# Score masks ahead of the products of both passes, and score banks in two alternating sets of three

**Trace summary.** One profiled execution on the slowest core, in us unless ns is written; L12 is line 12 of the kernel. 1 busy time (PEld: TensorE's weight loads), 2 busy tenths in 40 slices (PEclk: granted clock), 3 DMA queues, 4 the chain that ended last, 5 costly groups with the idle time before them and its releaser, 6 DMA issues.

```text
span 1312.8 us, 25609 instructions
## 1 busy us (share of the span) xinstructions
PE 1207.6 (92%) x8264; PEld 1000.3 (76%) x8264; DVE 732.1 (56%) x1512; ACT 486.5 (37%) x988; POOL 696.6 (53%) x984
## 2 busy tenths in 40 slices
PE   3799999999999999978999999999999999999950
PEld 3466666666666666568899999999999999999950
DVE  5777787878777876665334433343433334333554
ACT  2145454545454545533333323333322333322310
POOL 4234335353535351577567655576665566752675
PEclk9599999999999999989999999999999999999985
DMA  5776745454545455441321121131211222101366
GB/s 135 208 235 178 228 103 169 101 165 103 165 102 163 104 151 110 149 150 44 113 65 59 57 70 65 64 104 57 66 61 62 94 77 66 56 29 34 103 206 234
DMA packets 83100, 147.85 MB, mean 113 GB/s; under 512 B 9647, under 2 KB 60728, under 8 KB 78910
## 3 DMA queue, kind: packets, MB, share of 16 engines
q1 hardware_dynamic: 65344, 111.37, 29.7%
q0 software_dynamic: 7936, 26.60, 5.9%
q10 hardware_dynamic: 9728, 8.67, 2.1%
HBM read 93.05 MB, written 53.61 MB: 112 GB/s over the span
## 4 chain that ended last, share of the span: by engine, by line
PE 48%; POOL 1%; DVE 1%; issue 1%; DMA 0%; POOLq 0%; DVEq 0%
PE ps L77 47%; PE ps L1266 1%; DVE raw L1429 1%; POOL wf_hi L1546 1%; POOL wg_hi L1546 1%; DMA wg_hi<-slot_outputs,slot_all 0%; POOLq L1574 0%; POOL wp_lo L1546 0%; DVE al L1419 0%; DVE ah L1410 0%; DVE xl L1334 0%; DVEq L1574 0%; POOLq L1546 0%; DVE o_sb L1444 0%; DVE gated L1457 0%
## 5 line engine op out<-in xcount | busy, mean ns | idle before, releaser
L1493 POOL TENSOR_TENSOR al<-hid,ah 128x384 fp32r<-128x384 f32 (+1 forms) x176 | 187.4, 1065 | 232.7 <-DVE ah L1410 232.7
L1362 ACT ACTIVATE fc<-ps,b_fc 128x384 f32<-128x384 f32 (+1 forms) x192 | 115.6, 602 | 451.1 <-PE ps L77 451.1
L1457 DVE SCALAR_TENSOR_TENSOR gated<-ps,b_gate,fc 128x384 f32<-128x384 f32 (+1 forms) x192 | 123.4, 642 | 236.9 <-PE ps L77 226.4
L796 DVE TENSOR_REDUCE mx<-ps 128x2 f32<-128x256 f32 (+3 forms) x256 | 205.7, 818 | 39.0 <-PE ps L411 37.5
L411 PE MATMUL ps<-kst,qst 65*128 65x256 f32 (+2 forms) x512 | 149.8, 376 | 0.0
L579 ACT ACTIVATE probs<-ps 128x512 f32<-128x512 f32 (+1 forms) x256 | 125.3, 542 | 60.8 <-PE ps L437 59.8
L1444 DVE TENSOR_TENSOR o_sb<-ps,b_proj 128x256 f32<-128x256 f32 x80 | 33.9, 424 | 176.5 <-PE ps L77 176.5
L571 ACT ACTIVATE probs<-ps 128x256 f32<-128x256 f32 (+1 forms) x128 | 62.6, 490 | 151.6 <-PE ps L428 151.1
L937 POOL TENSOR_TENSOR rope_c<-qk_b,rope_table 128x512 f32<-128x512 f32 x32 | 42.6, 1330 | 128.1 <-ACT qk_b L607 128.0
L77 PE MATMUL ps<-xl,wg_hi 128*128 128x384 f32 (+1 forms) x384 | 103.1, 350 | 1.7 <-issue 1.7
L437 PE MATMUL ps<-qst,kst 66*128 66x512 f32 (+1 forms) x256 | 103.5, 448 | 0.0
(11 more groups left out here) (181 smaller groups left out, 2540.0 us busy)
## 6 DMA issues: line engine op xcount, KB each, us to landing
qk_parts<-hilo SPq DMA_DIRECT2D x32, 512.0 KB, 2.8
qst<-qk_parts SPq DMA_DIRECT2D x64, 256.0 KB, 4.8
kst<-qk_parts SPq DMA_DIRECT2D x64, 256.0 KB, 5.2
slot_tokens<-zeros POOLq DMA_DIRECT2D x12, 816.0 KB, 6.4
rows<-slot_tokens SPq DMA_DIRECT2D x24, 384.0 KB, 3.8
slot_outputs<-o_sb SPq DMA_DIRECT2D x72, 128.0 KB, 1.7
raw<-in_wf SPq DMA_DIRECT2D x8, 1024.0 KB, 5.2
raw<-in_wg SPq DMA_DIRECT2D x8, 1024.0 KB, 7.4
```

Source lines behind the costliest of these rows:

```text
L796: V.reduce_max(mx[:, g % 2, 2 * pr:2 * pr + 2, i], both[:, :, 0:P * (i + 1)], AXX)\
L1362: A(fc[:, hc % 2, 0:width], ps[:, FC + hc % 2, 0:width], ACT.Identity, bias=b_fc[:, e, hc:hc + 1]).then_inc(fc_out, 1)
L1457: V.scalar_tensor_tensor(gated[:, hc % 2, 0:width], ps[:, GATE + hc % 2, 0:width], b_gate[:, e, hc:hc + 1], fc[:, hc % 2, 0:width], ALU.ad ...
L1493: G.tensor_tensor(al[:, at, 0:width], hid[:, hc % 2, 0:width], ah[:, at, 0:width].bitcast(F32), ALU.subtract).then_inc(al_done, 1)
```

**Old kernel.**

| what | before |
|---|---|
| time, median of 3 runs | 1317.52 us (1317.09 to 1321.57) |
| the profiled execution's own time, and its span | 1314.68 us, 1312.8 us |
| busy over the span: TensorE, its weight loads, VectorE, ScalarE, GpSimd | 92%, 76%, 56%, 37%, 53% |
| from 300 to 400 us: TensorE, VectorE, ScalarE busy | 96.39 us, 81.45 us, 49.20 us of 100 |
| from 400 to 500 us: TensorE, VectorE, ScalarE busy | 97.99 us, 75.24 us, 48.13 us of 100 |
| granted clock from 300 to 500 us | 1.00 |

**Computes.**

```python
q = _apply_rope(q, cos, sin)
k = _apply_rope(k, cos, sin)
scores = jnp.einsum('bhqd,bhkd->bhqk', q, k) / jnp.sqrt(jnp.float32(dh))
causal = jnp.tril(jnp.ones((t, t), dtype=bool))
scores = jnp.where(causal[None, None, :, :], scores, -jnp.inf)
attn = jax.nn.softmax(scores, axis=-1)
out = jnp.einsum('bhqk,bhkd->bhqd', attn, v)
```

**Patch.** In each slot TensorE first waits for both passes' banks, then issues the masks of both passes, then the products of the first pass, then those of the second. The six score banks form two sets of three, one for even and one for odd slots; the second pass therefore waits for the exponentials of the slot two back in place of the tile two back. TensorE also waits once, ahead of the first step, for four projections' results to be read (`qk_out`). ScalarE and VectorE read the same shapes from the new banks.

```diff
+        def banks1(u):
+            return [3 * (u % 2) + n for n in range(1 if u < PAIRED else 2)]
+        def banks2(u):
+            return [3 * (u % 2) + n for n in (range(1, 3) if u < PAIRED else range(2, 3))]
+        def in_pairs(bank):
+            return ps[:, bank, :].rearrange("p (h k) -> p h k", h=2)
...
+            def free_banks(s, u, second):
+                wait(pe, red_done, 8 * s + u - 1 if there(s, 0, 31) else 8 * 32)
+                if second:
+                    t = s - 2
+                    wait(pe, exp_done, tiles2(t, u - 2, 1) if u >= 2 else tiles2(t - 1, u + 6, 1))
+            def mask1(u):
+                i = u // 2
+                if u < PAIRED:
+                    mm(in_pairs(banks1(u)[0])[:, :, bass.ts(i, P)], ident_bf[:],
+                       causal_bf[:].unsqueeze(1).to_broadcast([P, 2, P]), start=True, stop=False, skip_group_check=True)
+                    return
+                for bank in banks1(u):
+                    mm(ps[:, bank, bass.ts(i, P)], ident_bf[:], causal_bf[:], start=True, stop=False, skip_group_check=True)
+            def mask2(u):
+                j = u // 2
+                at = P * j - min(P * j, T - 2 * P)
+                if u >= PAIRED:
+                    mm(in_pairs(banks2(u)[0])[:, :, at:at + P], ident_bf[:], later_bf[:].unsqueeze(1).to_broadcast([P, 2, P]),
+                       start=True, stop=False, skip_group_check=True)
+                    return
+                for bank in banks2(u):
+                    mm(ps[:, bank, at:at + P], ident_bf[:], later_bf[:], start=True, stop=False, skip_group_check=True)
...
             def pass2(t, g, u):
...
                 for hh in range(2):
                     h = 2 * pr + hh
-                    wait(pe, exp_done, tiles2(t, u, hh) - 2)
-                    mm(ps[:, S2 + hh, P * j - q0:P * (j + 1) - q0], ident_bf[:], later_bf[:],
-                       start=True, stop=False, skip_group_check=True)
-                    mm(ps[:, S2 + hh, 0:T - q0], kst[0:ROWS, g, h, bass.ts(j, P)], qst[0:ROWS, g, h, q0:T],
+                    mm(ps[:, banks2(u)[hh], 0:T - q0], kst[0:ROWS, g, h, bass.ts(j, P)], qst[0:ROWS, g, h, q0:T],
                        start=False, stop=True, skip_group_check=True).then_inc(p2_done, 1)
...
-                        if there(b, 0, 7):
+                        first, second = there(b, 0, 7), not isinstance(b, int) or 0 <= s - 2 <= 31
+                        free_banks(s, u, second)
+                        if second and u < PAIRED:
+                            mask2(u)
+                        if first:
+                            mask1(u)
+                        if second and u >= PAIRED:
+                            mask2(u)
+                        if first:
                             pass1(b, g, u)
-                        if not isinstance(b, int) or 0 <= s - 2 <= 31:
+                        if second:
                             pass2(s - 2, (g - 2) % 4, u)
...
+            pe.wait_ge(qk_out, 4)
             body(0)
```

More of the change, by code:

```diff
@@ L196, in attention_phase @@
         ps = rt["ps"]
-        S1 = 0
-        S2 = 4
         pvb = ps[:, 6, :]
@@ L298, in tiles2 @@
             return TILES2 * t + (2 * u + hh + 1 if u < PAIRED else PAIRED + u + 1)
+        def banks1(u):
[4 more added lines that the diff above has]
+            return ps[:, bank, :].rearrange("p (h k) -> p h k", h=2)
         def scores1(u, width):
-            if width > 2 * P:
-                return [ps[:, S1 + 2 * (u % 2) + hh, 0:width] for hh in range(2)]
-            return [ps[:, S1 + 2 * (u % 2), width * hh:width * (hh + 1)] for hh in range(2)]
+            if u >= PAIRED:
+                return [ps[:, bank, 0:width] for bank in banks1(u)]
+            return [in_pairs(banks1(u)[0])[:, hh, 0:width] for hh in range(2)]
         def before_late(b):
@@ L393, in _ @@
             mm = nc.tensor.matmul
+            def free_banks(s, u, second):
[14 more added lines that the diff above has]
+                at = P * j - min(P * j, T - 2 * P)
+                if u >= PAIRED:
+                    mm(in_pairs(banks2(u)[0])[:, :, at:at + P], ident_bf[:], later_bf[:].unsqueeze(1).to_broadcast([P, 2, P]),
[3 more added lines that the diff above has]
+                    mm(ps[:, bank, at:at + P], ident_bf[:], later_bf[:], start=True, stop=False, skip_group_check=True)
             def pass1(b, g, u):
-                s = 4 * b + g
                 i, pr = u // 2, u % 2
@@ L399, in pass1 @@
                     wait(pe, ld_stack[g], 64 * (b + 1))
-                wait(pe, red_done, 8 * s + u - 1)
                 width = max(2 * P, P * (i + 1))
[L402 to L409, removed]
+                for hh, bank in enumerate(scores1(u, width)):
                     h = 2 * pr + hh
@@ L421, in pass2 @@
                 if u >= PAIRED:
-                    wait(pe, exp_done, tiles2(t, u, 0) - 2)
-                    bank = ps[:, S2 + pr, :].rearrange("p (h q) -> p h q", h=2)
-                    mm(bank[:, :, P * j - q0:P * (j + 1) - q0], ident_bf[:], later_bf[:].unsqueeze(1).to_broadcast([P, 2, P]),
-                       start=True, stop=False, skip_group_check=True)
                     for hh in range(2):
-                        last = mm(bank[:, hh, :], kst[0:ROWS, g, 2 * pr + hh, bass.ts(j, P)], qst[0:ROWS, g, 2 * pr + hh, q0:T],
+                        last = mm(in_pairs(banks2(u)[0])[:, hh, :], kst[0:ROWS, g, 2 * pr + hh, bass.ts(j, P)], qst[0:ROWS, g, 2 * pr + hh, q0:T],
                                   start=False, stop=True, skip_group_check=True)
@@ L571, in exps @@
                     A(probs[:, j % 2, 2 * pr:2 * pr + 2, P * j:T],
-                      ps[:, S2 + pr, :].rearrange("p (h q) -> p h q", h=2)[:, :, P * j - q0:T - q0], ACT.Exp,
+                      in_pairs(banks2(u)[0])[:, :, P * j - q0:T - q0], ACT.Exp,
                       scale=float(DH) ** -0.5).then_inc(exp_done, 1)
@@ L578, in exps @@
                         wait(act, pv_done, 4 * t + j - 1)
-                    A(probs[:, j % 2, 2 * pr + hh, P * j:T], ps[:, S2 + hh, P * j - q0:T - q0], ACT.Exp,
+                    A(probs[:, j % 2, 2 * pr + hh, P * j:T], ps[:, banks2(u)[hh], P * j - q0:T - q0], ACT.Exp,
                       scale=float(DH) ** -0.5).then_inc(exp_done, 1)
@@ L793, in body_slot @@
                     i, pr = u // 2, u % 2
-                    both = ps[:, S1 + 2 * (u % 2):S1 + 2 * (u % 2) + 2, :] if i > 1 else \
-                        ps[:, S1 + 2 * (u % 2), :].rearrange("p (h k) -> p h k", h=2)
+                    both = ps[:, banks1(u)[0]:banks1(u)[0] + 2, :] if u >= PAIRED else in_pairs(banks1(u)[0])
                     V.reduce_max(mx[:, g % 2, 2 * pr:2 * pr + 2, i], both[:, :, 0:P * (i + 1)], AXX)\
```

**After the run.** Faster: a run takes 1.1% less time than it did.

The changed kernel takes 1304.18 us (median of 4 runs, 1300.95 to 1304.85) against 1317.3 us: a ratio of 0.9889, 95% interval 0.9862 to 0.9916, or 13.1 us less. The profiled execution took 1304.85 us, its span 1303.0 us.

A forecast was written before the change was run, and what follows sets the result against it. TensorE's order of work was taken as the attention's bound, VectorE close behind; 20 + 9 = 29 us from masks and some 10 us from waits, partly the same time, two thirds arriving (24 us), gave 1293 us, range 1281 to 1309.

The forecast's parts named there:

- the direction: Whole kernel: the changed kernel predicted faster, chance 0.81, against 0.13 within 0.5% and 0.06 slower.
- The price of a lone mask: Attention, TensorE: fewer mask-to-product turns save about 0.16 us per slot below 4, 0.07 us from 4 on, 29 us total.
- The looser waits: Attention, second pass: banks free one slot earlier, waits on exponentials go, some 10 us, partly the same time as the masks.
- The share that arrives: Whole kernel: two thirds of the saving arrives, 24 us, since VectorE's row maxima already hold TensorE up in places.
- The strongest way to a slower kernel: Attention slots from 4 on: VectorE's maxima set the pace, products behind a further mask, 0.11 us x 128 = 14 us, about 1331 us.

**Why the direction and the price were right and the delivered share was not.**

**Main cause of the outcome.** The attention of a sequence runs in four steps of some 15 to 18 us, one for each group of four heads. The change took 3.58 us of TensorE's busy time out of a sequence (64.44 to 60.86 us) and 26.4 us out of the whole. A sequence in the middle became only 1.32 us shorter, because TensorE set the pace alone in two of the four steps. In the other two VectorE's work and its order were the limit, and TensorE waited there for what it no longer spent on masks. That is why 13.1 us arrived, 1317.3 to 1304.18 us. Most of the saving is the masks' order: with the banks alternating, but each mask back ahead of its own product, TensorE was busy 63.73 us a sequence and the kernel took 1313.85 us.

**The price of a lone mask was nearly right.** I had read from the distances between starts that a turn from a short mask to a product costs about 0.08 us, and summed 0.16 us for the early and 0.07 us for the late slots, 29 us in all. In the slots shown 0.14 and 0.07 us were saved, and with the masks put back ahead of their products the early slot took its old 0.97 us again. The order took 21.4 us out of TensorE's busy time (1202.6 us with the masks put back, 1181.2 us with them in front); some slots gave nothing, as the one ahead of the output projection, 1.04 us before and after. Waits are not the reason for the price: with the waits for exponentials gone, a lone mask and its product of 384 columns repeated every 0.31 us as before. That the product's weight load is the reason is a reading; no run varied the load alone. The Trainium skill, TensorE: Matmul & The Clock Gate, section "Step-by-step: what each phase is for", says that the next product's weights load while the current one runs; the trace agrees, in that the time was lost only where the product in front was short. The same page of the Trainium skill gives a load by its columns alone (section "LDWEIGHTS"), an estimate of 107 ns for 128 columns; the trace has 96 to 99 ns for the bf16 masks and 189 to 201 ns for the fp32 scores, and these measurements decide.

**The looser waits were worth about half of what I gave them.** I had put some 10 us on banks that come free a slot earlier, partly the same time as the masks. With the banks alternating and each mask ahead of its own product the kernel took 1313.85 us, ratio 0.9961, some 5 us. The waits did not all go: of 4.1 us in 200 us, in which masks waited for exponentials, 3.3 us remained, and the products with the values now waited 7.5 us for exponentials, partly beside a wait for VectorE. But the banks are what makes the order possible: masks in front with the old banks took 1350.89 us.

**The share that arrives was mis-sized.** The time came out in the stated range of 1281 to 1309 us, but 13.1 us arrived in place of 24; that the range holds it is owed to its width, not to the working. I spread the saving evenly over all groups, named VectorE's maxima as a brake and counted on two thirds, 24 us. I had looked at stretches of 100 us, in which TensorE is busy 96 to 98%. Cut at the groups, the trace of the kernel before showed TensorE full in two steps (16.42 of 16.42 us, 16.80 of 16.80) and idle in two (0.45 of 15.25 us, 1.44 of 17.86). The full ones returned 0.89 and 0.67 us, the others 0.10 and -0.34 us.

**What held the third group's step was GpSimd beside VectorE.** VectorE's copy of the values takes 2.53 us while GpSimd adds the output bias, and 0.68 us without. With that addition in an earlier place, held until VectorE's normalisation is over, the step fell from 18.20 to 16.37 us, as much as VectorE was spared in it (16.44 to 14.62 us busy), and the changed kernel to 1291.43 us; the kernel before, with the same edit, took 1309.98 us. So ScalarE's exponentials, for which TensorE also waited in that step, were not its limit. The same change is worth 18.6 us once that brake is off, and 21.0 us (1305.96 to 1284.97) with a shorter reciprocal root and the copy on ScalarE as well. A sequence gains 1.64 and 2.14 us then, still less than the 3.3 to 3.4 us of which TensorE is relieved there. The Trainium skill, SBUF — State Buffer, section "SBUF: two separate sides", says that VectorE and GpSimd share a pair of ports, for which VectorE contends with some kinds of instruction, and that whichever starts first holds the pair for its whole instruction. The trace agrees: the addition ends at 322.68 us (319.85 + 2.83), and the copy, begun at 320.70, ends at 323.23, some 0.55 us later.

**What held the first group's step was VectorE's order.** GpSimd's reciprocal root, made four dependent steps shorter, changed nothing there (15.14 us). VectorE's normalisation of the next sequence, moved one slot earlier on top of the edits above, brought this step from 15.15 to 14.62 us; in the whole time (1281.58 against 1284.97 us) the gain is not clear of noise.

**The strongest way to a slower kernel did not come.** It was that the products of the late slots stand behind one more mask and VectorE's maxima then come late. VectorE did hold parts of the kernel, but the late slots' products start 0.14 us after their first mask (312.46 to 312.60 us) in place of 0.08 us, not the 0.11 us later that I had priced, and all four steps together became shorter.

**Left open.** TensorE's transposes of the maxima, one a group, mark off the attention's steps. In the profiled executions the part behind the last of these marks is 2.1 us longer after the change (768.3 to 770.4 us), although the change does not touch it. It goes with the clock: in the 200 us behind that mark TensorE spent about 10 us at the lower level (0.5, which is 1.2 GHz) before and 20 us after. Over all fourteen kernels this part took 766 to 769 us with up to 14 us at that level, and 769 to 773 us with 17 to 24 us. So some 2 us of what did not arrive were lost there; why the clock differed, no run took apart. The first mark stands 0.9 us later, within the scatter of all these kernels (52.6 to 53.7 us).

**What to carry to other kernels.**

Cut the trace at the points that the schedule itself repeats, and ask for each piece which engine is full, before an amount saved on one engine is spread over all of them; an average of 97% over longer stretches can hide pieces in which that engine already waits. Where short products of another kind stand between long ones, distances between starts give their true price, and issuing them together needs buffers that are free a step earlier. When time saved on one engine does not arrive, look for operations of the next engine that take longer than elsewhere in the same trace, and at what runs beside them.

**What the runs showed of the hardware.**

The same VectorE instruction had lengths that depend on GpSimd's work beside it: the copy of 128x1024 floats 0.68 or 2.53 us, the product of two 128x512 operands 0.69 or 1.72 us, four normalisations of 128x256 1.37 or 2.83 us. VectorE's maxima, which read PSUM, showed no such stretch beside the addition: 0.41 us at 320.36 us beside it, 0.42 us at 317.59 us without it.

Without any masks, and so with less work for TensorE, the mean granted clock was 0.942 against 0.964, with stretches at 0.5 (1.2 GHz) in the midst of the attention that the changed kernel did not have. One of them began right after TensorE had waited 1.61 us for VectorE; after its 1.27 us wait at the same place the changed kernel kept 1.00. That the idle time brought this about was not tested.
